# Count matrix of a graph kernel: first visit of a strip written out, a loop with its own buffers for the others, and GpSimd as the engine that confirms edge features

## The edit

A strip's first visit is written out, with buffers of its own: one-hot set 0 and one of two `opening` tiles for its edge features. The strip's other visits are a loop with one-hot set 1 and a ring of four. The counters that order the work are doubled accordingly. VectorE, TensorE and ScalarE walk the 98 strips in unrolled code and load 14 table entries at a time; SyncE and GpSimd keep a loop over blocks of 14. GpSimd waits for the ring's transfers and raises `attrs`; the opening tiles are waited for by TensorE directly. The table of all node numbers is replaced by 32 lane numbers and a constant per strip, so the destination one-hot is a scalar_tensor_tensor.

Lines of the kernel before that the new ones replace are mostly left out; they stand above.

```diff
@@ -24,6 +24,7 @@
 D = 128
 WIN = 32
 NWIN = -(-N // WIN)
+ATONCE = 14
 NPAD = NWIN * WIN
 KB = -(-N // P)
 ROWS = KB * P
@@ -43,7 +44,6 @@
 HC = D // HEADS
 TOPK = 8
 MOST_EXACT = 256
-SRING = 8
 class Mem:
@@ -317,8 +317,18 @@
     return entries
+def every_window(m, eng, wins, body):
+    lo, end = Held(m, eng, "lo", NT - 2 * GT), Held(m, eng, "end", NT)
+    for first in range(0, NWIN, ATONCE):
+        for j, entry in enumerate(window_entries(m.nc, eng, wins, first, ATONCE)):
+            lo.set(entry & 511)
+            end.set(entry >> 9)
+            body(first + j, j % 2, lo.value, end.value)
 def phase_build(nc, d, edge_attr):
-
@@ -328,22 +338,28 @@
     with ExitStack() as ctx:
         m = Mem(nc, ctx, "bd")
+        KINDS = 2
+        MORE = 4
         codes = m.sb("codes", [P, KB * WIN], I16)
-        nodes = m.sb("nodes", [P, NPAD])
+        lane = m.sb("lane", [P, WIN])
         low = m.sb("low", [P, P], I16)
         shifts = m.sb("shifts", [P, NWIN])
...
+        hot_lo = m.sb("hot_lo", [P, KINDS, GT, P], BF16)
+        hot_hd = m.sb("hot_hd", [P, KINDS, GT, KB * WIN], BF16)
+        hot_d = m.sb("hot_d", [P, KINDS, GT, WIN])
+        opening = m.sb("opening", [P, 2, GT, D + 1])
+        ring = m.sb("ring", [P, MORE, GT, D + 1])
         seg = m.sb("seg", [WIN, 2, D + 1])
         most = m.sb("most", [P, 1])
         cnt_ps = [m.ps(f"cnt_ps{i}", [P, 2, 512]) for i in range(2)]
         seg_ps = [m.ps(f"seg_ps{i}", [WIN, 512]) for i in range(2)]
...
+        consts, emptied, attrs, past, past_act = (m.sem(n) for n in ("consts", "emptied", "attrs", "past", "past_act"))
+        hots = [[m.sem(f"hots{v}{j}") for j in range(GT)] for v in range(KINDS)]
+        counted = [[m.sem(f"counted{v}{j}") for j in range(GT)] for v in range(KINDS)]
+        dots, summed = ([m.sem(f"{n}{v}") for v in range(KINDS)] for n in ("dots", "summed"))
+        opened = [m.sem(f"opened{u}") for u in range(2)]
         arrived = [m.sem(f"arrived{i}") for i in range(2)]
+        stored = [m.sem(f"stored{u}") for u in range(2)]
         lows, places, dsts = (d[n] for n in ("lows", "places", "dsts"))
         MOST = NWIN * NG + 1
         vector, tensor, sync = to_flag(nc, m, d, "flag", most, MOST_EXACT, seg_ps[0][0:1, 0:P])
@@ -351,135 +367,147 @@
         @block.gpsimd
         def _(pool):
-            nc.gpsimd.memset(ring[:, :, :, D:D + 1], 1.0).then_inc(consts, 1)
             nc.gpsimd.iota(codes[:], [[1, KB * WIN]], base=0, channel_multiplier=0).then_inc(consts, 1)
             nc.gpsimd.iota(low[:], [[1, P]], base=0, channel_multiplier=0).then_inc(consts, 1)
             nc.gpsimd.iota(shifts[:], [[KB * WIN, NWIN]], base=0, channel_multiplier=0,
                            allow_small_or_imprecise_dtypes=True).then_inc(consts, 1)
-            nc.gpsimd.iota(nodes[:], [[1, NPAD]], base=0, channel_multiplier=0,
+            nc.gpsimd.iota(lane[:], [[1, WIN]], base=0, channel_multiplier=0,
                            allow_small_or_imprecise_dtypes=True).then_inc(consts, 1)
+            nc.gpsimd.memset(opening[:, :, :, D:D + 1], 1.0).then_inc(consts, 1)
+            nc.gpsimd.memset(ring[:, :, :, D:D + 1], 1.0).then_inc(consts, 1)
+            lo, end = Held(m, pool, "lo", NT - 2 * GT), Held(m, pool, "end", NT)
+            odd, landed = Held(m, pool, "odd", 1, 1), Held(m, pool, "landed", 8 * MOST + 24, 24)
+            with pool.Fori(0, NWIN, ATONCE) as w0:
+                for entry in window_entries(nc, pool, d["wins"], bounded(nc, pool.snap(w0), NWIN - ATONCE), ATONCE):
+                    lo.set(entry & 511)
+                    end.set(entry >> 9)
+                    with pool.Fori(pool.snap(lo.value + GT), end.value, GT):
+                        with pool.If(odd.value == 1):
+                            pool.wait_ge(arrived[1], landed.value)
+                            waited(pool, attrs)
+                            odd.set(0)
+                        with pool.Else():
+                            pool.wait_ge(arrived[0], landed.value)
+                            waited(pool, attrs)
+                            odd.set(1)
+                        landed.add(8)
         @block.sync
         def _(sp):
+            lo, end = Held(m, sp, "lo", NT - 2 * GT), Held(m, sp, "end", NT)
             n, due = Held(m, sp, "n", MOST, 1), Held(m, sp, "due", 8 * MOST, 8)
             sp.sem_inc(arrived[1], 8)
             sp.sem_inc(arrived[0], 16)
...
+            def edges(tile):
+                return edge_attr[bass.ds(bounded(nc, sp.snap(tile * P), NT * P - GE), GE), :].rearrange("(j p) f -> p j f", p=P)
+            with sp.Fori(0, NWIN, ATONCE) as w0:
+                for j, entry in enumerate(window_entries(nc, sp, d["wins"], bounded(nc, sp.snap(w0), NWIN - ATONCE), ATONCE)):
+                    lo.set(entry & 511)
+                    end.set(entry >> 9)
+                    sp.wait_ge(summed[0], bounded(nc, sp.snap(w0 + j + 1), NWIN))
                     waited(sp, past)
...
+                    sp.dma_start(opening[:, j % 2, :, 0:D], edges(lo.value)).then_inc(opened[j % 2], 16)
+                    with sp.Fori(sp.snap(lo.value + GT), end.value, GT) as tile:
+                        now = n.value
+                        to = ring[:, bass.ds(bounded(nc, sp.snap(now % MORE), MORE - 1), 1), :, 0:D].rearrange("p a j f -> p (a j) f")
+                        odd = bounded(nc, sp.snap(now % 2), 1)
+                        start, arrival = edges(tile), due.value
+                        sp.wait_ge(summed[1], now)
+                        waited(sp, past)
+                        with sp.If(odd == 1):
+                            sp.wait_ge(arrived[1], arrival)
+                            sp.dma_start(to, start).then_inc(arrived[1], 16)
+                        with sp.Else():
+                            sp.wait_ge(arrived[0], arrival)
+                            sp.dma_start(to, start).then_inc(arrived[0], 16)
+                        n.add(1)
+                        due.add(8)
             sync(sp)
         @block.vector
         def _(dve):
-            dve.wait_ge(consts, 5)
+            dve.wait_ge(consts, 6)
             n = Held(m, dve, "n", MOST, 1)
+            def visit(v, w, tile, used, free):
+                for j in range(GT):
+                    at = bass.ds(tile + j, 1)
+                    dve.wait_ge(counted[v][j], used)
+                    nc.vector.tensor_scalar(hot_lo[:, v, j, :], low[:], lows[:, at], None, ALU.is_equal)
+                    nc.vector.tensor_scalar(hot_hd[:, v, j, :], codes[:], shifts[:, w:w + 1],
+                                            places[:, at], ALU.add, ALU.is_equal).then_inc(hots[v][j], 1)
+                dve.wait_ge(summed[v], free)
+                nc.vector.scalar_tensor_tensor(out=hot_d[:, v, :, :], in0=lane[:].unsqueeze(1).to_broadcast([P, GT, WIN]), scalar=float(w * WIN),
+                                               in1=dsts[:, bass.ds(tile, GT)].unsqueeze(2).to_broadcast([P, GT, WIN]),
+                                               op0=ALU.add, op1=ALU.is_equal).then_inc(dots[v], 1)
             def body(w, u, lo, end):
...
+                visit(0, w, lo, w + 1, w + 2)
+                with dve.Fori(dve.snap(lo + GT), end, GT) as tile:
+                    visit(1, w, bounded(nc, tile, NT - GT), n.value, n.value + MORE - 1)
                     n.add(1)
-            windows(m, dve, d["wins"], body)
+            every_window(m, dve, d["wins"], body)
             dve.wait_ge(emptied, NWIN + 2)
             vector(dve, nc.vector.tensor_reduce(most[:], d["bound"][:], AX.X, ALU.max))
         @block.tensor
         def _(pe):
...
+            pe.wait_ge(consts, 6)
+            for v in range(KINDS):
+                for j in range(GT):
+                    pe.sem_inc(counted[v][j], 1)
+            pe.sem_inc(summed[0], 2)
+            pe.sem_inc(summed[1], MORE)
             pe.sem_inc(emptied, 2)
             n = Held(m, pe, "n", MOST, 1)
...
+            def visit(v, u, attr, used, sem, landed):
                 for j in range(GT):
...
+                    first = v == 0 and j == 0
+                    left = hot_lo[:, v, j, :]
+                    pe.wait_ge(hots[v][j], used)
+                    nc.tensor.matmul(cnt_ps[u][:, 0, :], left, hot_hd[:, v, j, 0:512], start=first, stop=True, skip_group_check=True)
+                    nc.tensor.matmul(cnt_ps[u][:, 1, 0:KB * WIN - 512], left, hot_hd[:, v, j, 512:], start=first, stop=True, skip_group_check=True).then_inc(counted[v][j], 1)
+                pe.wait_ge(dots[v], used)
+                pe.wait_ge(sem, landed)
                 for j in range(GT):
...
+                    ins = nc.tensor.matmul(seg_ps[u][:, 0:D + 1], hot_d[:, v, j, :], attr(j), start=v == 0 and j == 0, stop=True, skip_group_check=True)
+                ins.then_inc(summed[v], 1)
             def body(w, u, lo, end):
                 pe.wait_ge(emptied, w + 1)
-                waited(pe, past_pe)
-                visit(u, True)
```

(56 more changed lines are left out.)

## What the kernel has to compute

```python
AT[s, n] = number of edges with src == s and dst == n      # 3200 x 3136 counts, bf16
se[n, :] = sum of edge_attr_128[e, :] over edges with dst[e] == n, and the degree of n in a last column
# used as, for example
s = jax.ops.segment_sum(x[src], dst, n)                    # = AT.T @ x
a = jax.ops.segment_sum(act_e, dst, num_segments=n) / deg  # needs se
```

## The kernel as it stood

| what | value |
|---|---|
| median of 3 executions | 2547.24 us (2546.3 to 2549.02) |
| profiled execution, its own time | 2554.16 us |
| its span | 2552.5 us |
| count-matrix stage, first compare to last strip's copy | 43.15 to 538.68 us |
| VectorE busy in 37 to 546 us | 366.5 us |
| TensorE matmul busy in 37 to 546 us | 403.3 us |
| granted TensorE clock in 37 to 546 us | 0.98 of full speed |

### Its profile

One profiled execution on the slowest core, in us unless ns is written; L12 is line 12 of the kernel. 1 busy time (PEld: TensorE's weight loads), 2 busy tenths in 40 slices (PEclk: granted clock), 3 DMA queues, 4 the chain that ended last, 5 costly groups with the idle time before them and its releaser, 6 DMA issues. The chain is left out here.

```text
span 2552.5 us, 37847 instructions
## 1 busy us (share of the span) xinstructions
PE 2030.5 (80%) x7917; PEld 809.5 (32%) x7918; DVE 1694.7 (66%) x3433; ACT 771.7 (30%) x1532; POOL 796.3 (31%) x854
## 2 busy tenths in 40 slices
PE   4888877759979977877778787877762979998998
PEld 2333333324446511211111121211111445544454
DVE  6877776748865579998888898888981432331112
ACT  1012222220101155555555455555540111220000
POOL 3000000000000047777777777777773000000000
PEclk8999999979979955555555555555566999998999
DMA  2222222231122211111111111111113232221110
GB/s 84 80 78 75 76 72 74 73 85 50 54 80 66 55 15 16 19 18 20 17 20 16 20 19 18 20 17 20 17 21 86 78 105 76 70 83 32 60 27 25
DMA packets 198286, 123.51 MB, mean 48 GB/s; under 512 B 33689, under 2 KB 197659, under 8 KB 198249
## 3 DMA queue, kind: packets, MB, share of 16 engines
q1 hardware_dynamic: 164770, 106.66, 14.4%
q0 software_dynamic: 25600, 13.16, 3.9%
q10 hardware_dynamic: 7878, 3.22, 0.5%
HBM read 92.81 MB, written 30.14 MB: 48 GB/s over the span
## 5 line engine op out<-in xcount | busy, mean ns | idle before, releaser
L1339 POOL DMA_INDIRECT g_parts<-heads,at_rowno x768 | 734.6, 957 | 248.9 <-issue 245.3
L808 PE MATMUL g_agg<-g_AT,g_parts 128*128 (+1 forms) x2625 | 528.2, 362 | 40.9 <-PEq L873 31.7
L1395 PE MATMUL at_s_ps<-at_none,at_identb 128*128 128x448 bf16 x700 | 374.1, 534 | 218.3 <-ACT g_parts L1432 130.2
L1396 PE MATMUL at_s_ps<-at_ajp,at_pick 12*128 12x448 bf16 x700 | 372.4, 532 | 0.0
L808 PEld LDWEIGHTS g_agg<-g_AT,g_parts 128*128 128x128 bf16 x2625 | 260.5, 100 | 300.0 <-issue 40.1
L439 PE MATMUL bd_cnt_ps<-bd_hot_hd,bd_hot_lo 128*128 128x512 bf16 x542 | 206.6, 389 | 96.8 <-DVE bd_hot_hd L411 61.9
L411 DVE TENSOR_SCALAR bd_hot_hd<-bd_codes,bd_shifts,gi_places 128x800 bf16<-128x800 int16 x542 | 261.3, 482 | 0.0
L1432 ACT COPY at_S<-at_s_ps 128x448 f32<-128x448 f32 x350 | 181.6, 532 | 165.6 <-PE at_s_ps L1396 118.1
L410 DVE TENSOR_SCALAR bd_hot_lo<-bd_low,gi_lows 128x128 bf16<-128x128 int16 x542 | 136.3, 251 | 134.3 <-issue 89.0
L1395 PEld LDWEIGHTS at_s_ps<-at_none,at_identb 128*128 128x128 bf16 x700 | 73.6, 105 | 468.5 <-ACT g_parts L1432 229.8
L1432 ACT COPY g_parts<-at_s_ps 128x448 f32<-128x448 f32 x350 | 181.0, 531 | 130.2 <-PE at_s_ps L1396 122.1
(11 more groups left out here) (353 smaller groups left out, 2075.2 us busy)
## 6 DMA issues: line engine op xcount, KB each, us to landing
bd_ring<-in_edge_attr SPq DMA_DIRECT2D x271, 128.0 KB, 2.2
g_parts<-heads,at_rowno POOLq DMA_INDIRECT x800, 2.4
g_parts<-ptab SPq DMA_DIRECT2D x12, 672.0 KB, 5.9
ptab<-g_stage SPq DMA_DIRECT2D x14, 336.0 KB, 2.9
c_inv<-inv SPq DMA_DIRECT2D x14, 224.0 KB, 3.2
c_xT<-xT SPq DMA_DIRECT2D x14, 224.0 KB, 2.7
g_meT<-meT SPq DMA_DIRECT2D x14, 224.0 KB, 2.6
g_ind<-ind SPq DMA_DIRECT2D x14, 224.0 KB, 4.6
```

What stands on the lines that cost most here:

```text
L808: ins = nc.tensor.matmul(out, d["parts"][:, k, part, :], d["AT"][:, k, bass.ds(c * CH, CH)], start=(k == 0 and part == 0), stop=(k == KB - ...
L1339: nc.gpsimd.indirect_dma_start(G[:, k, :], None, heads, bass.IndirectOffsetOnAxis(ap=rowno[:, k:k + 1], axis=0)).then_inc(q[f"gath{half}"] ...
L1395: nc.tensor.matmul(s_ps[n % SIDES][:, 0:CH], identb[:], none[:, cols], start=True, stop=False)
L1396: nc.tensor.matmul(s_ps[n % SIDES][:, 0:CH], pick[:, h, :], ajp[:, cols], start=False, stop=True).then_inc(q["smm"], 1)
```

## Forecast, written ahead of the run

VectorE was taken to pace the count-matrix stage. Terms: loads -60, first compare -2, second one-hot set -15, static addresses -5, loop set-up and program fetching +30, sum -52 us: predicted 2495 us, range 2462 to 2535.

## Timing with the edit

The edit saved 3.1% of the run time.

| | before | after |
|---|---|---|
| median | 2546.79 us (2546.3 to 2549.02, 4 runs) | 2468.75 us (2467.96 to 2468.84, 4 runs) |
| span of the profiled execution | 2552.5 us | 2467.1 us |
| count-matrix stage, first compare to the reduction at its end | 43.2 to 538.7: 495.6 us | 41.4 to 459.1: 417.6 us |
| first compare of the stage | 43.15 us | 41.44 us |

The ratio is 0.9691, 95% interval [0.9674, 0.9708]: 78 us less. The stage is 78.0 us shorter and begins 1.7 us earlier. What follows it takes about as long as before: from 546 us on the span before had 2006.5 us, and from the like point, 466.1 us, the span after has 2001.0 us. The profiled execution of before was itself some 7 us above its median, so the two spans differ by 85 us; 5.5 of these lie behind the stage.

The account below looks back on a forecast made before the run.

Parts of the forecast that it names:

- 78 us become 18: 60 us off: VectorE's pair boundaries in the count-matrix stage: 7 table loads instead of 49 cut "issue" idle, 60 us off.
- The forecast of 2.5 us for a boundary of 14 entries: VectorE's boundaries in the count-matrix stage: estimated 2.5 us each with 14 entries per load, against 1.60 us at pair boundaries.
- A visit costs VectorE about 1.42 us: Count-matrix stage: 1.42 us from one visit's first compare to the next's; 271 visits make 385 us, the rest idle.
- A second set should take back some 15 of the 41 us: Second one-hot buffers let a strip's first visit start while TensorE still reads the last: 15 of VectorE's 41 us wait.
- I allow 0.3 us for each of 98 strips, 30 us: Cost in the count-matrix stage of per-strip loop set-up and fetching four engines' longer programs: 30 us added.
- a gain of 5 us for static addresses: Static addresses in the 98 first visits of strips save 5 us.
- The forecast's rival: Slower kernel if VectorE stalls over 1.1 us per unrolled strip; at 1.2 us, +36 us, 2583 us; chance of slower 0.12.
- Dropping the wide node iota brings the first compare forward by about 2 us: Start of the count-matrix stage: without the wide node iota the first compare comes about 2 us earlier.
- Moving its confirmation to GpSimd gives nothing: SyncE's confirmation of edge-feature arrivals: moving it gains 0 us, and costs nothing unless GpSimd's loop is slower than a visit.

## Looking back

### Why the forecast had the direction and the range, and the wrong reasons

The forecast was 2495 us, 52 us less than before, with a range of 2462 to 2535. Measured were 2468.75 us, 78 us less. The forecast took VectorE as the pace of the stage. That fits the kernel before, and the gain did come out of VectorE's idle time: its compares and masks take as long after as before. But it fits the changed kernel only in part, as TensorE's matmuls now fill 394 of 418 us (403 of 496 before) and VectorE's work 357. The split of the sum was wrong in three terms and on one point that it took as free. That the sum came within 26 us of the measured change, and the time inside the range, is in good part luck: judged in the changed kernel, the term for the loads was some 59 us too large and those for the second set and for the form of the code were 30 and 45 us too small, and some 10 us of the gain are not accounted for.

**The main cause.** The gain comes mainly from untying VectorE from TensorE, by a second set of one-hot tiles for the first visit of each strip. With the changed kernel put back to one set, it took 2513.4 us instead of 2468.75: 44.7 of the 78 us. Over the whole stage the time from the start of a visit's last VectorE operation, the mask of destinations, to the next compare adds up to 184.5 us before, 99.8 after, and 147.9 with one set put back; the rest of VectorE's visit hardly changed. Straight-line code for VectorE and TensorE is worth 22 us more: the changed kernel with those two engines in the old loops, at two entries per load, took 2492.3 us, and with all in its new form but also two entries per load 2470.0. Of the remaining 11 us (78 less 44.7 and 22) the longer loads are 1.3; the others were not measured apart. They need not be one thing, as the parts act on each other, and a second set as the only change to the kernel before was not run.

**"78 us become 18: 60 us off", by 7 loads instead of 49: this step failed.** The idle time called "issue" did fall from 80 to 19 us, nearly as forecast, but not for that reason. With all 49 loads back in the changed kernel, it took 2470.0 us, and that idle time was 24 us. With 14 entries per load as the only change to the kernel before, the time fell by 16 us only: 44 us of "issue" went, and 22 us came back as waits for TensorE. With one tile set a pause of VectorE seems to be also time in which TensorE catches up, so not all of an idle row is gain. With two sets, TensorE takes the visits of a two-visit strip at 1.34 us each without waiting, and VectorE's pause at a load is in part covered by its lead (read from the trace, not tried by itself). The forecast of 2.5 us for a boundary of 14 entries was near: the pauses at the six boundaries inside the stage were 1.43 to 3.34 us, 14 us in all and 2.3 us on average; the first of the seven loads stands ahead of the stage.

**"A visit costs VectorE about 1.42 us": one of the fastest was read as typical.** Of the steps from one visit of VectorE to the next, the median in the kernel before was 1.61 us, and 1.42 is near the least. Even these 1.42 us hold a step of 0.30 us from the mask to the next compare, which can shrink to 0.13 us with two sets. So what the second set could take back was hidden in the term that the forecast left alone.

**"A second set should take back some 15 of the 41 us": far too small, 44.7 us.** The forecast priced only the 41 us that the rows name as a wait for TensorE. With one set put back into the changed kernel these were 51 us against 23, but 6.5 us of "issue" and some 13 us in pauses too short for a row (the next compare 0.32 us after the mask's start, instead of 0.14) came with the same edit. An "issue" row too can hang on the tie. At one pair boundary of the kernel before, VectorE's pause was 1.44 us and the table load began 0.5 us after the start of the last mask; at one of the changed kernel with VectorE and TensorE in the same loops, the pause was 0.81 us and the load began at 280.2 us, ahead of the mask at 280.30 that precedes it in the program. So there the instruction stream had a lead over the engine that it did not have at the boundary before. "Advanced Engine Details and Errata" of the Trainium skill, Sequencer Loop, states that engine instructions are pushed into a queue, and that more can be read and queued while a control instruction runs; the trace agrees, with the load ahead of the mask by 0.1 us.

**"I allow 0.3 us for each of 98 strips, 30 us": wrong sign.** This cost was to come from loop set-up and from fetching a longer program, against a gain of 5 us for static addresses. All "issue" pauses of VectorE in the stage add up to 19 us, and 14 of them are the boundaries with their long loads, so no stall of this size for the longer program shows. The straight-line form saved 22 us (20 without the earlier first compare), 0.2 us per strip, where +25 us stood for the two together; static addresses by themselves were not tried. This and the undersized term for the second set are why the sum fell 26 us short, with the oversized load term against them. The forecast's rival, a slower kernel if each strip cost "over 1.1 us", did not come about; by its own terms the sum turns positive at 0.84 us already (82 us of gains over 98 strips).

**"Dropping the wide node iota brings the first compare forward by about 2 us": it was 1.7 us.**

**"Moving its confirmation to GpSimd gives nothing": right for the kernel before, where TensorE waited only 2.3 us for SyncE, but wrong as a judgement of the part.** With the confirmation put back to SyncE the changed kernel took 2555.1 us, 86 us more. With SyncE confirming, the smaller buffering of edge features, two opening tiles and a ring of four instead of a ring of eight, ends the whole gain: SyncE then gives the word for a ring visit only on its way to the transfer two further on, and an opening transfer in between waits until TensorE has emptied an opening tile. It is mainly that tie and not SyncE's speed: with seven opening tiles instead of two SyncE's confirmation took 2477.0 us, and 8 us were left.

### What to carry to other kernels

Where two engines pass one buffer back and forth, one engine's idle rows can contain the other's catching up: test a second buffer first; here it took back more than the row that names the wait. A cost in the instruction stream (a table load, a loop's turn) can be hidden in part where the stream has a lead over its engine: here 49 loads or 7 made 1.3 us with two sets, and 16 us with one. When one in-order queue both issues transfers and confirms earlier ones, its confirmations inherit its waits for a free buffer; give it more buffers, or confirm elsewhere; here either gave back 78 or more of the 86 us.

### What the runs showed of the hardware

A load of 2 table entries took 0.53 us on VectorE, and one of 14 took 1.57 us in the median and up to 3.19 us; of the seven, four took 1.3 to 1.6 us and three about 3.2, and why, no run shows. "DMA: Bandwidth & Descriptors" of the Trainium skill, Latency and other measured facts, gives about 600 ns as the floor of such a load; the measured 0.53 us is a little below.

The long loads stand on all engines at a block's end, and behind some of them TensorE had nothing to do. After the loads of 328.2 to 332.2 us it waited 2.74 us for an opening tile. The timeline after, and the granted clock of three stretches of it (us, busy us of PE, PEld, DVE, ACT, POOL, then PEclk):

```profile
334.50 0.61 PEld L479 LDWEIGHTS bd_seg_ps<-bd_opening,bd_hot_d 128*32 128x32 f32 x4 [3.12 <-issue]
334.53 1.04 PE L479 MATMUL bd_seg_ps<-bd_opening,bd_hot_d 128*32 128x129 f32 x4 [2.74 <-DMA bd_opening<-in_edge_attr]
```

```profile
330.00:334.00 4.00, 1.44 (x9) 0.59 (x8) 3.71 (x14) 1.06 (x3) 0.00 (x0) 1.00 0.20 58
334.00:338.00 4.00, 3.47 (x13) 1.61 (x14) 1.53 (x5) 0.00 (x0) 0.00 (x0) 0.57 0.31 90
338.00:342.00 4.00, 4.00 (x25) 2.00 (x24) 3.51 (x14) 2.13 (x6) 0.00 (x0) 1.00 0.35 103
```

After TensorE had been idle from about 331.8 to 334.5 us, the granted clock was 0.57 for the stretch from 334 us, near the lower of its two levels (1.2 of 2.4 GHz), and full again in the next. From 240 to 440 us it was 0.95 in the changed kernel and 1.00 with two entries per load, where no wait for an opening tile is listed (six for GpSimd's confirmation are, 5.5 us). Both took the same time within 1.3 us, so the shorter "issue" idle of 14 entries (19.3 against 23.9 us) and what these waits cost about cancel; this is read from the rows and was not tried.
